# Graph attention of a GNN block: no work on GpSimd, the inverse of the denominators in 20 rows, the mean added by TensorE

### What is the reference?

```python
ft = jnp.einsum('nhd,ed->nhe', hh, W_fc)
a1 = jnp.einsum('nhd,hd->nh', ft, attn_l)
a2 = jnp.einsum('nhd,hd->nh', ft, attn_r)
e = jax.nn.leaky_relu(a1[src] + a2[dst], negative_slope=NEG_SLOPE)
m = jax.ops.segment_max(e, dst, num_segments=n)
ee = jnp.exp(e - m[dst])
denom = jax.ops.segment_sum(ee, dst, num_segments=n)
alpha = ee / denom[dst]
agg = jax.ops.segment_sum(alpha[:, :, None] * ft[src], dst, num_segments=n)
res = jnp.einsum('nhd,ed->nhe', hh, W_res)
return jax.nn.relu((res + agg).reshape(n, H * D))
```

### What does the change do?

In a tile, VectorE now makes the larger branch in one operation: max(v - 0.8 a1, u). ScalarE adds a1 as the bias of the exponential, and VectorE cuts the result at 1 and multiplies by the counts in one operation, two tiles later, for all tiles. GpSimd only fills the ones; ScalarE copies the features. ScalarE copies one row of denominators of a head instead of 64; transfers bring the two rows into 20 rows of 125, VectorE inverts them there, and they go through DRAM back into 64 partitions a head. TensorE adds the normalized mean to the residual in PSUM through the identity matrix, ScalarE takes the Relu, and VectorE adds it to x_T. Declarations of semaphores are left out of the diff.

```diff
@@ -539,7 +539,7 @@
                 dve.tensor_tensor(uv[:, :, 0], a2, e_max[:, :, :], ALU.subtract).then_inc(chain, 1)
                 dve.scalar_tensor_tensor(out=uv[:, :, 1], in0=a2, scalar=0.2, in1=e_max[:, :, :],
                                          op0=ALU.mult, op1=ALU.subtract).then_inc(chain, 1)
-                dve.tensor_scalar(g.a1_fifth[:, :, :], a1, 0.2, None, ALU.mult).then_inc(chain, 1)
+                dve.tensor_scalar(g.a1_shift[:, :, :], a1, -0.8, None, ALU.mult).then_inc(chain, 1)
                 for t in range(NT):
                     dve.wait_ge(turned, t + 1)
                     dve.tensor_copy(uv_rows[:, t * TT:(t + 1) * TT], ps[t % 2][0:2 * H, 0:TT]).then_inc(row_kept, 1)
@@ -556,43 +556,37 @@
 def stage_gat_attend(nc, g):
     g.new_stage()
     SLOTS = 5
     n2 = 2 * NT
-    WEIGHED_BY_DVE = [i for i in range(n2) if i % 5 in (0, 2)]
-    WEIGHED_BY_POOL = [i for i in range(n2) if i not in WEIGHED_BY_DVE]
+    LAG = 2
     assert n2 % SLOTS == 0
+    inv_dram = nc.dram_tensor("gat_inv_dram", (n2, TT), F32).ap()
     with ExitStack() as c:
         u_wide = g.sb(c, "u_wide", [TT, 2, N], F32)
         v_wide = g.sb(c, "v_wide", [TT, 2, N], F32)
         ft_one = g.sb(c, "ft_one", [TT, 2, NT, P], F32)
         ring = g.sb(c, "gat_ring", [TT, SLOTS, N], F32)
         den = g.sb(c, "gat_den", [P, N], F32)
+        den_few = g.sb(c, "gat_den_few", [n2, TT], F32)
         agg = g.sb(c, "gat_agg", [P, N], F32)
...
         ps = g.psum
         own = (slice(0, 64), slice(64, 128))
         other = (slice(64, 128), slice(0, 64))
@@ -606,153 +600,151 @@
         with nc.Block() as block:
             @block.sync
             def _(sp):
+                def load_uv(p, h):
+                    for wide_t, o in ((u_wide, 0), (v_wide, H)):
+                        sp.dma_start(wide_t[:, h], g.uv_dram[bass.ds(p * 2 + h + o, 1), :].partition_broadcast(TT)).then_inc(uv_loaded[h], 16)
+                def load_next(p):
+                    for h in range(2):
+                        sp.wait_ge(high_s, n2 * p + NT * (h + 1))
+                        load_uv(p + 1, h)
+                def spread(q):
+                    for h in range(2):
+                        sp.wait_ge(taken, 2 * q + 3 + h)
+                        sp.dma_start(den_few[NT * h:NT * (h + 1), :], den[64 * h:64 * h + 1, :]).then_inc(gathered, 16)
+                    sp.wait_ge(inv_s, q + 1)
+                    sp.dma_start(inv_dram, den_few[:, :]).then_inc(inv_stored, 16)
+                    sp.wait_ge(inv_stored, 16 * q + 16)
+                    for h in range(2):
+                        sp.dma_start(den[own[h], :], inv_dram[NT * h:NT * (h + 1), :].rearrange("(o b) n -> o (b n)", o=1).partition_broadcast(64)).then_inc(inv_loaded, 16)
                 for h in range(2):
-                    for wide_t, o in ((u_wide, 0), (v_wide, H)):
-                        sp.dma_start(wide_t[:, h], g.uv_dram[h + o:h + o + 1, :].partition_broadcast(TT)).then_inc(uv_loaded[h], 16)
-                with sp.Fori(1, KT) as p:
-                    for h in range(2):
-                        sp.wait_ge(high_s, n2 * p - n2 + NT * (h + 1))
-                        for wide_t, o in ((u_wide, 0), (v_wide, H)):
-                            sp.dma_start(wide_t[:, h], g.uv_dram[bass.ds(p * 2 + h + o, 1), :].partition_broadcast(TT)).then_inc(uv_loaded[h], 16)
+                    load_uv(0, h)
+                load_next(0)
+                with sp.Fori(1, KT - 1) as p:
+                    spread(p - 1)
+                    load_next(p)
+                spread(KT - 2)
+                spread(KT - 1)
             @block.gpsimd
             def _(pool):
-                def wait(sem, value):
-                    pool.wait_ge(sem, value)
-                    pool.sem_inc(pool_turn, 1)
-                def load_ft(p, h):
-                    ftp = g.ft[:, :, bass.ds(p, 1), :].squeeze(2)
-                    pool.tensor_copy(ft_one[:, h, :, own[h]], ftp[:, :, own[h]]).then_inc(ft_s, 1)
-                def body(p, q):
-                    for i in range(n2):
-                        if i == 0:
-                            wait(used, n2 * p + SLOTS)
-                            load_ft(p, 1)
-                        if i == NT + 5:
-                            wait(used, n2 * p + NT + SLOTS)
-                            load_ft(nc.gpsimd.snap((p + 1) % KT) if q is not None else 1, 0)
-                        if i in WEIGHED_BY_POOL:
-                            wait(exp_s, n2 * p + i + 1)
-                            pool.tensor_tensor(ring[:, i % SLOTS], ring[:, i % SLOTS], g.counts_T[:, i % NT], ALU.mult).then_inc(prob_pool, 1)
-                pool.memset(ft_one[:, 0, :, other[0]], 1.0).then_inc(ones_s, 1)
-                pool.wait_ge(ones_s, 1)
-                pool.memset(ft_one[:, 1, :, other[1]], 1.0).then_inc(ones_s, 1)
-                load_ft(0, 0)
-                pairs(pool, body)
+                for h in range(2):
+                    pool.memset(ft_one[:, h, :, other[h]], 1.0).then_inc(ones_s, 1)
             @block.scalar
             def _(act):
                 act.sem_inc(taken, 2)
-                def lower(p, i):
-                    h, j = i // NT, i % NT
-                    act.wait_ge(uv_loaded[h], 32 * p + 32)
-                    act.wait_ge(used, n2 * p + i + 1)
-                    act.activation(ring[:, i % SLOTS], v_wide[:, h], ACT.Identity,
-                                   bias=g.a1_fifth[:, j, bass.ds(2 * p + h, 1)]).then_inc(low_s, 1)
+                def load_ft(p, h):
+                    ftp = g.ft[:, :, bass.ds(p, 1), :].squeeze(2)
+                    act.activation(ft_one[:, h, :, own[h]], ftp[:, :, own[h]], ACT.Copy).then_inc(ft_s, 1)
                 def take(p, h):
                     act.wait_ge(used, n2 * p + NT * (h + 1) + SLOTS)
                     act.wait_ge(added, p + 1)
                     for n, (c0, w) in enumerate(CHUNKS):
-                        act.activation(den[own[h], c0:c0 + w], ps[3 * h + n][other[h], 0:w], ACT.Copy)
+                        act.activation(den[64 * h:64 * h + 1, c0:c0 + w], ps[3 * h + n][other[h].start:other[h].start + 1, 0:w], ACT.Copy)
                         op = act.activation(agg[own[h], c0:c0 + w], ps[3 * h + n][own[h], 0:w], ACT.Copy)
                     op.then_inc(taken, 1)
+                def relu(q, n):
+                    c0, w = CHUNKS[n]
+                    act.wait_ge(res_s, 3 * q + n + 1)
+                    act.activation(agg[:, c0:c0 + w], ps[6 + n % 2][:, 0:w], ACT.Relu).then_inc(relu_s, 1)
                 def body(p, q):
-                    AHEAD = 2
-                    for i in range(AHEAD):
-                        lower(p, i)
                     for i in range(n2):
+                        h, j = i // NT, i % NT
                         act.wait_ge(high_s, n2 * p + i + 1)
-                        act.activation(ring[:, i % SLOTS], ring[:, i % SLOTS], ACT.Exp).then_inc(exp_s, 1)
-                        if i + AHEAD < n2:
-                            lower(p, i + AHEAD)
-                        if i == 3 and q is not None:
-                            take(q, 1)
+                        act.activation(ring[:, i % SLOTS], ring[:, i % SLOTS], ACT.Exp,
+                                       bias=g.a_cols[:, j, 0, bass.ds(2 * p + h, 1)]).then_inc(exp_s, 1)
+                        if i == 4:
+                            if q is not None:
+                                take(q, 1)
+                            act.wait_ge(used, n2 * p + SLOTS)
+                            load_ft(p, 1)
+                        if q is not None and i in (16, 18):
+                            for n in ((0, 1) if i == 16 else (2,)):
+                                relu(q, n)
+                        if i == NT + 5:
+                            act.wait_ge(used, n2 * p + NT + SLOTS)
+                            load_ft(nc.scalar.snap((p + 1) % KT) if q is not None else 1, 0)
                     take(p, 0)
+                load_ft(0, 0)
                 pairs(act, body)
                 take(KT - 1, 1)
+                for n in range(3):
+                    relu(KT - 1, n)
             @block.vector
             def _(dve):
                 dve.sem_inc(used, SLOTS)
                 dve.sem_inc(added, 1)
-                dve.sem_inc(res_added, 1)
-                def invert(q, n):
-                    c0, w = CHUNKS[n]
-                    dve.wait_ge(taken, 2 * q + 4)
-                    dve.tensor_scalar(den[:, c0:c0 + w], den[:, c0:c0 + w], 0.5, None, ALU.max).then_inc(clamped, 1)
-                    dve.wait_ge(clamped, 3 * q + n + 1)
-                    dve.reciprocal(den[:, c0:c0 + w], den[:, c0:c0 + w]).then_inc(inv_s, 1)
+                dve.sem_inc(relu_s, 1)
+                def raise_(p, i):
+                    h, j = i // NT, i % NT
+                    if j == 0:
+                        dve.wait_ge(uv_loaded[h], 32 * p + 32)
```

(90 more changed lines are left out.)

### What did one profiled run look like?

The page is one execution under the profiler, slowest core; times in us unless marked ns, Lnnn a source line. Parts: engine busy times, 40 slices in busy tenths (PEclk is TensorE's granted clock), DMA queues, the critical chain, the costliest instruction groups (busy, mean ns, idle before and its releaser), DMA issues. The chain is left out here.

```text
span 3688.0 us, 35346 instructions
## 1 busy us (share of the span) xinstructions
PE 2985.7 (81%) x11282; PEld 1966.6 (53%) x11283; DVE 2014.5 (55%) x2699; ACT 949.7 (26%) x1453; POOL 369.0 (10%) x211
## 2 busy tenths in 40 slices
PE   6887599983666666679999997779999999786996
PEld 4554466741233333345557777446666666574663
DVE  7886389915999996240116554544455455443113
ACT  1112111103656553121001111323222322323111
POOL 0000000002444441000000002010000000010112
PEclk9999799996888788889999998989999999897997
DMA  1000211011000000000010100010000000007224
GB/s 45 0 0 0 96 53 49 30 59 76 28 27 27 27 14 0 22 30 1 0 31 16 28 10 26 0 28 0 13 13 0 13 13 0 17 9 268 91 90 156
DMA packets 111061, 130.11 MB, mean 35 GB/s; under 512 B 22916, under 2 KB 92762, under 8 KB 110744
## 3 DMA queue, kind: packets, MB, share of 16 engines
q1 hardware_dynamic: 104353, 110.90, 9.0%
q0 software_dynamic: 6640, 18.32, 1.6%
HBM read 104.45 MB, written 24.73 MB: 35 GB/s over the span
## 5 line engine op out<-in xcount | busy, mean ns | idle before, releaser
L768 PE MATMUL bank<-gat_ring,ft_one 125*128 125x418 f32 x720 | 331.7, 620 | 219.4 <-DVE gat_ring L729 219.4
L768 PEld LDWEIGHTS bank<-gat_ring,ft_one 125*128 125x128 f32 x720 | 160.1, 230 | 385.8 <-DVE gat_ring L729 220.2
L1741 PE MATMUL bank<-att_prob,att_v 125*128 125x418 f32 x720 | 285.9, 513 | 2.7 <-ACT att_raw L1799 2.7
L1854 DVE TENSOR_REDUCE att_top<-bank 125x1 f32<-125x418 f32 x360 | 203.4, 589 | 143.7 <-PE bank L1713 139.0
L1806 ACT ACTIVATE att_prob<-bank 125x418 f32<-125x418 f32 x360 | 162.6, 521 | 419.1 <-PE bank L1731 419.0
L640 POOL TENSOR_TENSOR gat_ring<-gat_ring,counts_T 125x1250 f32<-125x1250 f32 x72 | 226.6, 3148 | 274.0 <-ACT gat_ring L674 274.0
L718 DVE SCALAR_TENSOR_TENSOR gat_ring<-u_wide,a_cols,gat_ring 125x1250 f32<-125x1250 f32 x120 | 223.6, 1876 | 40.3 <-ACT gat_ring L656 40.3
L253 PE MATMUL bank<-y_T,hot_dst 125*125 x1125 | 215.6, 345 | 36.0 <-DVE y_T L201 31.5
L253 PEld LDWEIGHTS bank<-y_T,hot_dst 125*125 x1125 | 153.7, 137 | 97.0 <-issue 56.5
L911 DVE CUSTOM_DVE_ANT_0 masked<-a_wide,no_edge 125x1250 bf16<-125x1250 f32 x120 | 175.0, 1458 | 54.2 <-DMA a_wide<-a_rows_dram 35.3
L201 DVE TENSOR_SCALAR y_T<-node_ids,edge_cols 125x1250 f16 x375 | 203.1, 542 | 0.0
(11 more groups left out here) (400 smaller groups left out, 4821.0 us busy)
## 6 DMA issues: line engine op xcount, KB each, us to landing
moe_w<-in_L_ffn_w_dram SPq DMA_DIRECT2D x16, 1152.0 KB, 15.1
moe_down_dram<-moe_slots SPq DMA_DIRECT2D x27, 384.0 KB, 2.3
a_wide<-a_rows_dram SPq DMA_DIRECT2D x12, 610.4 KB
u_wide<-uv_rows_dram SPq DMA_DIRECT2D x12, 610.4 KB
v_wide<-uv_rows_dram SPq DMA_DIRECT2D x12, 610.4 KB
counts_T<-in_L_mix_w_qkv_dram SPq DMA_DIRECT2D x18, 384.0 KB, 4.5
mix_w<-in_L_mix_W_qkv_dram SPq DMA_DIRECT2D x18, 384.0 KB, 3.6
att_w<-in_L_ffn_qkv_w_dram SPq DMA_DIRECT2D x18, 384.0 KB, 4.3
```

The lines of the kernel that those rows point to most:

```text
L768: op = pe.matmul(ps[3 * h + n][:, 0:w], ft_one[:, h, j], ring[:, i % SLOTS, c0:c0 + w], start=(j == 0), stop=(j == NT - 1))
L1741: op = pe.matmul(ps[n][:, 0:wd], v[:, j, h:h + 2], prob[:, i % 2, c0:c0 + wd], start=(j == 0), stop=(j == NT - 1))
L1854: dve.tensor_reduce(top[:, s % MC // NC, s % NC:s % NC + 1], ps[6 + s % 2][0:TT, 0:wd], AX_X, ALU.max).then_inc(reduced, 1)
```

### How long did it take before?

| | before |
|---|---|
| profiled execution, its own time | 3689.74 us |
| its span in the trace | 3688.0 us |
| TensorE / VectorE busy over the span | 81% / 55% |
| ScalarE / GpSimd busy over the span | 26% / 10% |
| one stretch of the stage, 953 to 1043 us: VectorE busy | 84.70 of 90 us |
| there, ScalarE / TensorE / GpSimd busy | 55.18 / 57.72 / 39.20 us |
| there, TensorE's granted clock | 0.83 |

### Did it help?

New time over old: 0.9493, so faster.

The kernel after takes 3501.63 us (median of four runs, 3497.98 to 3504.48) against 3689.41 us before: 187.8 us less, a ratio of 0.9493 (95% interval 0.9477 to 0.951). The forecast was 3537 us, with 3518 at the low end: the direction holds, the gain was larger than the range allowed.

The account below looks back on a forecast made before the run. The prediction took VectorE to bound the stage: six pairs falling from 89 to 62.5 us save 159 us, less 6 us of waiting leaves 153, with an equal tail; from 3689.41 us it predicted 3537 us, between 3518 and 3570.

Parts of the forecast that it names:

- VectorE bounds the stage, and its operations are stretched by GpSimd: In the 120-tile stage of 532 us: VectorE busy nearly throughout, its raise 1.88 us on average against 1.42 at least.
- Both operations would run at the raise's best time: VectorE's two operations left in each tile would take 2 x 1.42 = 2.84 us, 57 us a head pair.
- A pair of heads as 62.5 us of work and 1 us of waiting: 57 us of tiles, about 4.5 for normalization, addition and inverse, a little issue time; about 1 us waiting for transfers.
- Six equal pairs: Every head pair of the stage would save the same: 6 x (89 - 62.5) = 159 us.
- the tail: After the stage, three wide reciprocals are traded for three dependent transfers; the time would stay about equal.
- the 153 us of the forecast: Predicted saving: 159 us over six pairs, less 6 us in all of VectorE waiting for transfers.
- The strongest way to the other side: Every transfer hop costs 15.1 us: VectorE waits some 25 us in five pairs, 35 at the end; about 3692 us.

### Why was the prediction right about the cause and too small by 35 us?

The main cause of the gain is that GpSimd and VectorE shut each other out in this stage, and the change takes GpSimd out. On a tile VectorE does the raise (the larger branch of the leaky ReLU), the weighing (the multiplication by the counts) and, before the change, in three tiles of five the clamp (the cut at 0). With GpSimd's weighing alone moved to VectorE, the kernel before fell from 3687.4 to 3577.2 us: 110 of the 188 us, although VectorE got more work. With the weighing given back to GpSimd in the kernel after, time rose from 3501.6 to 3579.9 us, although VectorE lost 60% of its weighings. Multiplications on GpSimd that no engine waits for cost 140 us in one run, so it is GpSimd's work on the memory that costs, and not a place in the chain of dependences; the runs do not separate its reading from its writing.

The step that failed is the size of the stage after the change: six pairs of heads at 63.5 us each, 381 us, where 349.6 were measured. The third and fourth points below divide up the difference.

- **VectorE bounds the stage, and its operations are stretched by GpSimd: right.** Without GpSimd the raise took 1.50 us in place of 1.88, the weighing 1.45 in place of 1.98. VectorE's own work on the tiles even rose: 120 raises, 72 clamps and 48 weighings, at the unstretched 1.50, 0.81 and 1.45 us, were 308 us before; 120 raises and 120 weighings are 354 us after. The stretch before adds up to 45 us in the raises, 56 in the clamps, 26 in the weighings and 22 in the cuts of the denominators (18 operations, 28.1 us, at 0.36 us each without GpSimd), 149 us in all; less the 46 us of added work that leaves 103 us, near the 110 measured. The Trainium skill, "SBUF — State Buffer", section "Who interferes with whom", says that a VectorE instruction with two inputs in SBUF contends with a GpSimd instruction that reads SBUF, and that this is an exclusive lock; the traces agree: with the weighing given back to GpSimd a raise of 3.65 us ended 1.32 us after GpSimd's operation did, and with the multiplications that no engine waits for a GpSimd operation of 33.7 us ended only when VectorE paused.
- **Both operations would run at the raise's best time, 1.42 us, 2.84 us a tile: right in the sum, in part by luck.** The two started 2.80 us apart from tile to tile. Their durations were 1.50 and 1.45 us, 2.95 in all; each starts some 0.07 us before the one ahead of it ends, which the forecast did not have.
- **A pair of heads as 62.5 us of work and 1 us of waiting: mis-sized, the first part of the step that failed.** A pair took 60.2 us: 20 x 2.80, two operations of 1.38 us each by their pitch (the time from start to start), 0.3 us of waiting, and 1.1 us for the cut and inverse of the denominators that were estimated at 1.5; the issue time and most of the waiting that were added don't exist. That is 3.3 us in each of five pairs, 16.5 us.
- **Six equal pairs: mis-sized, the second part.** The first pair has no inverse, normalization or addition behind it and took about 53 us, 10 less than 63.5; and the stretch ends with the start of the last raise, so that another 5 us of the last pair lie in the tail. Together the stage from first to last raise was forecast at 381 us and took 349.6; before it took 532.1, against a forecast base of 534. With the tail below, the 153 us of the forecast become 153 + 31.4 - 1.9 - 1.2 = 181.3 us in the stage. The 6.5 us between that and the 187.8 lie outside it: about 1.5 us are ScalarE's lower step, which the first raise no longer waits for, and the rest is in code that is the same, whose time differs by some us from run to run.
- **The tail, what follows the last raise, stays equal: right.** From the last raise to the end of the last addition 33.2 us before and 34.4 after: three wide inverses went and three dependent transfers came.
- **The strongest way to the other side, transfers of 15.1 us a hop: did not happen.** The broadcast load took 4.3 us, and in the five pairs with other work to do VectorE never waited for a transfer.
- **The rest of the gain.** With the wide inverse put back the kernel after took 3541.0 us, so the inverse in 20 rows is worth 39 us. From the 3577.2 us of the kernel before without GpSimd's weighing to the 3501.6 after are 76 us, so some 36 are left for ScalarE's lower step, for which VectorE waited 18.5 us between 960 and 1280 us of the run at 3577.2, for VectorE's residual additions, 18 operations of 0.58 us, and for GpSimd's copies of features. These were not run one by one; how they share it is open. The stages that follow took 2239.8 to 2249.6 us in the traces of kernels that are alike there, so the 36 us are uncertain by some us.

### What carries over to other kernels?

Before giving a slow second engine a share of elementwise work, compare the minimum with the mean of the first engine's operations: a mean well above the minimum can be waiting that stands inside the duration and shows in no idle time. A run that takes the second engine out tells. Here 12 tiles in 20 on GpSimd cost more than VectorE needed to do them itself. When an engine is then busy 59.7 of 60 us, forecast it as the sum of its pitches (from start to start), pair by pair with the first and last pair apart; allowances for issue and waiting on top need a row that shows them.

### What did the runs show of the hardware that was not expected?

- VectorE's durations overlap: operations of 1.46 and 1.51 us follow each other at 1.37 and 1.43 us.
- Not every VectorE operation is held up by GpSimd. Not held were the reciprocals (128 x 416 took 2.75 us beside a GpSimd weighing of 2.46 us in the kernel before, and 20 x 125 took 0.93 us beside a multiplication of 1.07 us that nobody waited for) and the addition of a PSUM bank, 0.575 to 0.590 us in the kernel before. Held were the operations with two tiles in SBUF: the normalization went from 1.45 to 3.20 us on average when GpSimd weighed again; in the kernel before no GpSimd weighing ran during it. The clamp of one tile at 0, one input, was held as well: its median in the kernel before was 0.81 us, its longest 3.50.
- ScalarE copies one row of 418 in 0.51 us, as long as 64 rows: copying one row of denominators saved it nothing.
- TensorE's granted clock in the stage was 0.81 to 0.83 before, a mean between its two levels, and 1.00 from the second pair on after, the 2.4 GHz level. Its longest wait for a weighed tile fell from 9.4 to 2.5 us. After the change VectorE, the bound, waited only 0.3 us in such a pair, for ScalarE's Relu, so the faster clock had next to nothing to give there.
